# Cross-attention and mixture-of-experts kernel: rank constants loaded ahead of the up weights, roots of late batches between the row scatters, and a new order of the front part

## The diff under test

Three things. SyncE issues the load of the small constants `m16` (rank matrices) before the four loads of the up weights instead of after them. The table `FRONT` has new numbers, so every engine has another order in the front part: `prev` of batch 0 (the first rank matmul, which needs `m16`) moves from ahead of the second transpose to behind the first transposed softmax, `rstd_x` of batches 2 and 3 falls between scatters of batches 1 and 2, all eight scatters of batch 0 come ahead of those of batch 1, and `rstd0` of batch 3 moves behind `rstd_x` of batch 0. `queries` gets a wait of its own for its transposed rows, as it may now come ahead of `scores` of the same batch.

```diff
 FRONT = dict(
-    t_x=(8.2, 10.0, 16.5, 19.7),
-    xt=(9.3, 12.6, 17.6, 21.5),
-    s=(11.3, 13.9, 18.7, 22.5),
-    q=(12.3, 14.9, 32.3, 41.8),
-    stats=(4.6, 7.7, 9.3, 10.8),
-    rstd0=(6.3, 9.4, 16.0, 17.3),
-    std=(7.4, 10.5, 17.0, 18.3),
-    mask=(12.3, 14.8, 19.6, 25.2),
-    exp=(14.1, 20.0, 23.1, 27.0),
+    t_x=(8.2, 10.1, 15.9, 19.1),
+    xt=(9.4, 11.3, 18.0, 21.2),
+    s=(11.3, 16.9, 22.1, 24.2),
+    q=(12.4, 14.2, 27.0, 41.3),
+    stats=(4.6, 7.7, 9.2, 10.8),
+    rstd0=(6.3, 9.4, 10.9, 26.9),
+    std=(7.4, 10.5, 12.0, 28.0),
+    mask=(12.3, 17.8, 24.6, 30.0),
+    exp=(14.0, 19.8, 26.1, 31.5),
...
-    router=(27.3, 30.8, 39.8, 48.2),
-    stats2=(23.5, 28.3, 37.7, 46.9),
-    rstd_x=(25.2, 30.0, 42.7, 68.6),
-    shift2=(26.5, 32.6, 44.6, 69.8),
-    xn=(28.4, 32.9, 45.0, 70.1),
-    choose=(29.8, 32.7, 41.5, 50.5),
-    prev=(9.5, 36.3, 45.3, 53.8),
-    rank=(33.9, 36.6, 45.8, 54.4),
-    pos=(35.5, 37.3, 46.5, 55.1),
-    hi=(10.0, 11.2, 11.8, 13.4, 15.6, 18.1, 18.8, 31.4),
-    lo=(10.9, 12.6, 14.3, 19.7, 21.4, 23.1, 32.3, 34.0),
-    total=(38.3, 55.7),
-    list=(39.3, 56.4),
-    spread=(41.5, 58.6),
-    wlist=(44.3, 59.1),
+    router=(25.3, 35.9, 46.9, 50.5),
+    stats2=(23.1, 33.7, 42.1, 47.5),
+    rstd_x=(25.9, 35.8, 44.7, 55.0),
+    shift2=(27.1, 37.0, 45.9, 56.2),
+    xn=(27.6, 37.3, 46.2, 56.5),
+    choose=(27.2, 37.8, 49.1, 52.4),
+    prev=(18.4, 32.7, 49.6, 55.8),
+    rank=(30.2, 40.8, 52.2, 56.6),
+    pos=(31.3, 41.7, 55.2, 57.2),
+    hi=(10.0, 11.8, 12.6, 13.3, 15.5, 17.3, 18.5, 22.9),
+    lo=(12.2, 13.9, 15.7, 17.4, 19.1, 20.8, 22.5, 24.2),
+    total=(43.0, 57.9),
+    list=(43.7, 58.5),
+    spread=(46.5, 60.7),
+    wlist=(51.9, 61.3),
...
-    d0=(36.2, 38.8, 58.1, 71.9),
-    d1=(37.5, 40.1, 59.4, 73.2),
-    d2=(50.2, 41.4, 60.8, 74.5),
...
-    d7=(56.8, 49.0, 67.3, 81.2),
-    set_s=(9.1,),
-    set_v=(9.2,),
+    d0=(31.9, 43.5, 56.0, 66.5),
+    d1=(33.2, 45.8, 57.3, 67.9),
+    d2=(34.6, 47.1, 58.6, 69.2),
...
+    d7=(42.1, 53.7, 65.2, 75.8),
+    set_s=(9.3,),
+    set_v=(9.4,),
...
                 sp.dma_start(xg[n][:], tiles_in(x, n)).then_inc(x_in[n], 16)
+            sp.dma_start(m16[:], small).then_inc(s["small_in"], 16)
             for n in range(B):
                 part = slice(n * E // B, (n + 1) * E // B)
                 sp.dma_start(up_sb[:, part], up_t[:, part]).then_inc(up_in[n], 16)
-            sp.dma_start(m16[:], small).then_inc(s["small_in"], 16)
             sp.dma_start(ctx_sb[:], ctx).then_inc(s["ctx_in"], 16)
...
             def queries(n):
 
+                pe.wait_ge(s["tr_sb"], tr_turn["x", n] + 1)
                 if n < 2:
                     pe.wait_ge(s["wi_c_sb"], 1)
                 else:
```

More of the change, by code:

```diff
@@ L74 @@
-    t_x1=(24.5, 28.8, 37.4, 46.4),
-    x1t=(26.4, 30.0, 38.5, 47.5),
-    router=(27.3, 30.8, 39.8, 48.2),
-    stats2=(23.5, 28.3, 37.7, 46.9),
-    rstd_x=(25.2, 30.0, 42.7, 68.6),
-    shift2=(26.5, 32.6, 44.6, 69.8),
-    xn=(28.4, 32.9, 45.0, 70.1),
-    choose=(29.8, 32.7, 41.5, 50.5),
-    prev=(9.5, 36.3, 45.3, 53.8),
-    rank=(33.9, 36.6, 45.8, 54.4),
-    pos=(35.5, 37.3, 46.5, 55.1),
-    hi=(10.0, 11.2, 11.8, 13.4, 15.6, 18.1, 18.8, 31.4),
-    lo=(10.9, 12.6, 14.3, 19.7, 21.4, 23.1, 32.3, 34.0),
@@ L87 @@
-    total=(38.3, 55.7),
-    list=(39.3, 56.4),
-    spread=(41.5, 58.6),
-    wlist=(44.3, 59.1),
-    setup=(6.1,),
-    d0=(36.2, 38.8, 58.1, 71.9),
-    d1=(37.5, 40.1, 59.4, 73.2),
-    d2=(50.2, 41.4, 60.8, 74.5),
[L95 to L98, removed]
-    d7=(56.8, 49.0, 67.3, 81.2),
-    set_s=(9.1,),
-    set_v=(9.2,),
+    t_x=(8.2, 10.1, 15.9, 19.1),
+    xt=(9.4, 11.3, 18.0, 21.2),
+    s=(11.3, 16.9, 22.1, 24.2),
@@ new lines @@
+    q=(12.4, 14.2, 27.0, 41.3),
[4 more added lines that the diff above has]
+    exp=(14.0, 19.8, 26.1, 31.5),
+    f=(15.7, 21.4, 31.7, 35.2),
+    soft=(16.2, 21.8, 32.9, 35.6),
+    t_pr=(18.0, 28.7, 34.8, 37.6),
+    pt=(19.2, 30.0, 36.7, 38.9),
+    pv=(20.1, 30.7, 38.7, 44.5),
+    res=(22.0, 32.6, 40.7, 46.4),
+    t_x1=(23.2, 33.8, 43.5, 48.6),
+    x1t=(24.4, 35.0, 44.7, 49.8),
+    router=(25.3, 35.9, 46.9, 50.5),
@@ L102 @@
+    setup=(6.1,),
+    d0=(31.9, 43.5, 56.0, 66.5),
+    d1=(33.2, 45.8, 57.3, 67.9),
+    d2=(34.6, 47.1, 58.6, 69.2),
+    d3=(36.9, 48.4, 59.9, 70.5),
+    d4=(38.2, 49.7, 61.3, 71.8),
+    d5=(39.5, 51.0, 62.6, 73.1),
+    d6=(40.8, 52.4, 63.9, 74.5),
+    d7=(42.1, 53.7, 65.2, 75.8),
+    set_s=(9.3,),
+    set_v=(9.4,),
     set_s_sb=(10.7,),
```

## The computation

```python
# x: (4, 512, 128), ctx: (4, 77, 128), 8 experts, hidden 352, the best 2 taken
def L0_xattn(v, k, q, wi, mask):
    q, k, v = q @ wi, k @ wi, v @ wi
    scores = where(mask, q @ k.T / sqrt(128), -1e10)
    return q + softmax(scores) @ v

def L0_ffn(x, norm_scale, w_router, w_up, w_down):
    xn = rms_norm(x, norm_scale)
    scores = einsum('bsd,ed->bse', xn, w_router)
    _, ids = top_k(scores, 2)
    c = take_along_axis(softmax(scores), ids)
    val, gate = split(einsum('bsd,ehd->bseh', xn, w_up), 2)
    y = einsum('bseh,edh->bsed', val * silu(gate), w_down)
    return sum(take_along_axis(y, ids) * c) + x

x = x + L0_xattn(ctx, ctx, layernorm(x), wi, mask)
x = x + L0_ffn(layernorm(x), ...)
x = x + L1_xattn(layernorm(x), ctx, ...)     # relu(x W) relu(ctx W) scores, softmax, @ ctx
x = x + L1_ffn(layernorm(x), ...)            # sigmoid gate times relu(k)^2 @ W_v
```

## The kernel as it stood

| | before |
|---|---|
| median of 3 runs | 235.73 us (234.54 to 237.36) |
| profiled execution, own time | 235.71 us |
| its span in the trace | 233.9 us |
| TensorE (PE) busy | 183.3 us, 78% |
| VectorE (DVE) busy | 149.5 us, 64% |
| GpSimd (POOL) busy | 114.7 us, 49% |
| ScalarE (ACT) busy | 113.0 us, 48% |
| 32 scatters into `slots` (L473), 969 ns each | 31.0 us |
| granted TensorE clock, mean | 0.839 |

### Its profile

One profiled execution on the slowest core, in us unless ns is written; L12 is line 12 of the kernel. 1 busy time (PEld: TensorE's weight loads), 2 busy tenths in 40 slices (PEclk: granted clock), 3 DMA queues, 4 the chain that ended last, 5 costly groups with the idle time before them and its releaser, 6 DMA issues.

```text
span 233.9 us, 4413 instructions
## 1 busy us (share of the span) xinstructions
PE 183.3 (78%) x1254; PEld 164.1 (70%) x1254; DVE 149.5 (64%) x589; ACT 113.0 (48%) x302; POOL 114.7 (49%) x136
## 2 busy tenths in 40 slices
PE   3609596968522089999999999999799678999971
PEld 2509485868420079889999999999688346788751
DVE  1742488996660047878788787777507976457942
ACT  2153699332100236555565777776300488555450
POOL 1486323468777677536885444444411211134380
PEclk9955957555555559999999999999999999589997
DMA  6998000011113424233222221210024400000023
GB/s 166 365 359 280 0 3 3 0 34 50 47 57 83 99 70 99 84 79 84 53 65 78 61 69 57 72 45 27 34 94 153 137 0 3 0 1 3 0 71 108
DMA packets 16304, 18.08 MB, mean 77 GB/s; under 512 B 2412, under 2 KB 13805, under 8 KB 16266
## 3 DMA queue, kind: packets, MB, share of 16 engines
q1 hardware_dynamic: 14010, 13.12, 19.6%
q0 software_dynamic: 2272, 4.69, 5.8%
HBM read 12.07 MB, written 6.73 MB: 80 GB/s over the span
## 4 chain that ended last, share of the span: by engine, by line
PE 48%; DVE 15%; DMA 9%; POOL 8%; SPq 7%; ACT 6%; issue 6%; DVEq 0%; POOLq 0%
PE bank L709 10%; POOL slots L473 7%; PE bank L700 5%; PE bank L692 5%; DMA m<-in_small 4%; PE bank L694 4%; PE bank L693 4%; PE bank L561 3%; PE bank L585 2%; PE bank L762 2%; DVE xg L1269 2%; SPq L400 2%; DMA yb<-y_rows 2%; SPq L399 2%; PE bank L681 1%
## 5 line engine op out<-in xcount | busy, mean ns | idle before, releaser
L489 POOL DMA_INDIRECT y_rows<-ys,dst_row x39 | 37.6, 965 | 34.7 <-DVE ys L1224 32.3
L473 POOL DMA_INDIRECT slots<-xr,pos x32 | 31.0, 969 | 14.6 <-issue 8.7
L692 PE MATMUL bank<-up_hi,rows_hi 128*128 x78 | 29.4, 377 | 8.2 <-DVE rows_lo L1217 8.1
L709 PE MATMUL bank<-down_sb,hid_t 128*128 (+1 forms) x234 | 32.7, 276 | 1.3 <-ACT hid_t L923 1.3
L434 POOL TENSOR_TENSOR rstd<-ve,power 128x4 f32<-128x4 f32 x16 | 16.8, 1053 | 31.9 <-DVE ve L1041 31.8
L709 PEld LDWEIGHTS bank<-down_sb,hid_t 128*128 128x128 f32 (+1 forms) x234 | 29.2, 191 | 2.5 <-issue 1.8
L923 ACT ACTIVATE hid_t<-bank 128x384 f32<-128x384 f32 x39 | 19.2, 492 | 16.3 <-PE bank L700 15.9
L693 PE MATMUL bank<-up_sb,rows_hi 128*128 x78 | 25.8, 331 | 0.0
L694 PE MATMUL bank<-up_hi,rows_lo 128*128 x78 | 25.8, 331 | 0.0
L919 ACT ACTIVATE xk<-bank 128x352 f32<-128x352 f32 x39 | 18.1, 463 | 15.7 <-PE bank L694 14.3
L1224 DVE COPY ys<-bank 128x128 f32<-128x128 f32 x39 | 11.3, 291 | 16.7 <-PE bank L709 16.7
(11 more groups left out here) (180 smaller groups left out, 409.2 us busy)
## 6 DMA issues: line engine op xcount, KB each, us to landing
up_sb<-in_up_t SPq DMA_DIRECT2D x4, 704.0 KB, 8.3
xb<-slots SPq DMA_DIRECT2D x39, 65.0 KB, 1.9
yb<-y_rows SPq DMA_DIRECT2D x4, 512.0 KB, 3.9
xg<-in_x SPq DMA_DIRECT2D x4, 256.0 KB, 4.9
down_sb<-in_down_t SPq DMA_DIRECT2D x1, 1024.0 KB, 12.8
out_rows<-xh SPq DMA_DIRECT2D x4, 256.0 KB, 2.3
y_rows<-ys,dst_row POOLq DMA_INDIRECT x39, 2.2
slots<-in_spare_rows SPq DMA_DIRECT2D x8, 65.0 KB
```

The lines of the kernel that those rows point to most:

```text
L473: pool.indirect_dma_start(out=slots_dram, out_offset=bass.IndirectOffsetOnAxis(ap=pos[:, n, at:at + 1], axis=0), in_=xr[n][:, t, :], in_of ...
L489: pool.indirect_dma_start(out=y_dram, out_offset=bass.IndirectOffsetOnAxis(ap=dst_row[:, b:b + 1], axis=0), in_=ys[b % RING][:], in_offset ...
L692: mm(dst[:, 0:H], rows_hi[par][:], w_hi, start=True, stop=False)
L709: last = mm(ht_bank[par][:, HP:HP + D], hid_t[par][0:kk, c * P:(c + 1) * P], down_sb[0:kk, c, bass.ds(e, 1), :].rearrange("p o c -> p (o c)"),
```

## Expected

The prediction took the latency of the front part as the bound. Block 9 at about 86.5 against 99.91, with the same work behind it, made 13.4 us less: 222.5 us, 8 in 10 between 219 and 228.

## Measured

The kernel now needs 6.3% less time.

| | before | after |
|---|---|---|
| median | 235.46 us (234.54 to 237.36, 4 runs) | 221.46 us (219.56 to 224.16, 4 runs) |
| ratio, 95% interval | | 0.937 (0.928 to 0.946) |
| span of the profiled execution | 233.9 us | 222.4 us |
| first scatter into `slots` | 47.84 us | 36.12 us |
| root of batch 3 | 79.12 us | 58.35 us |

The kernel became 14.0 us faster. The profiled execution of the changed kernel is the slowest of the four, 224.16 us, 2.7 us over the median, so the traces differ by only 11.5 us: 14.3 us are gained at block 9, of which 1.7 us are lost again up to the end of the blocks and 1.1 us behind them.

A forecast was written before the change was run, and what follows sets the result against it.

The forecast's parts named there:

- The stall of TensorE at the first rank matmul goes away, but scores of batch 0 are held to 13.3 us by ScalarE: Front part: TensorE's 7.99 us stall goes; ScalarE's up weight copy precedes the score factor, so scores start near 13.3, not 18.9.
- First scatter at 36.5 us: GpSimd's first row scatter: planned at 31.9 in the new table, plus about 4.5 us lag, giving 36.5 instead of 47.84.
- 32 scatters and three roots as one full train of 45 us: GpSimd: 32 scatters at 1.26 us, three roots at 1.2 and 1 us of waiting end near 81.5, ten earlier.
- The root of batch 3 among the scatters lets the blocks begin near 68 us: GpSimd's root of batch 3 comes near 60, so expert blocks begin near 68, soon after the last list, fifteen earlier.
- Block 9 is held by the landing of the last scatters, and the stores of spare rows are off the path: Before block 9: scatters' end 81.5, plus 2.2 to land and 2.8 to load, gives 86.5; spare stores start 14 us earlier.
- Work behind block 9 is the same: After block 9, the rest of the kernel was claimed to take the same work as before, with no gain or loss.

## Looking back

### Why the prediction was right, and where its steps were not

The forecast was 222.5 us with a range of 219 to 228; the change took the kernel from 235.5 to 221.5 us. **The main cause is the new order of the front part.** With the new order and the old place of the load, the kernel took 221.50 us (233.8 for the kernel before on the same chip), and the traces show no gain from the load beside it. With the load moved alone, in the old order, it took 231.92 us against 233.8; with the load and the root of batch 3 moved, but the rest of the old order, 228.75 us against 234.9.

At block 9, the first block of the second list, the parts nearly add up. It came 14.3 us earlier (99.91 to 85.57). Of this, 10.6 us are SyncE's first load of a block, which waits until the scatters of batches 0 and 1 have landed (the first scatter came 11.7 us earlier), and 3.8 us are the root of batch 3, which in the kernel before held back SyncE's ninth load, and with it the spare stores behind it. The kernels in between agree: block 9 came 5.1 us earlier with the load alone, 3.7 us with the root alone and 9.3 us with both; the rest of the order gave the other 5.1.

Point by point:

- **The stall of TensorE at the first rank matmul goes away, but scores of batch 0 are held to 13.3 us by ScalarE: right.** They started at 13.76, behind a wait of 4.17 us for the score factor, instead of 18.9. With the load of the constants left last they started at 13.20: the forecast left out that the load moved ahead delays the up weights by one place of SyncE. It also left open which of the two edits removes the stall. Either does: the constants loaded early, or the rank matmul moved behind the first transposed softmax (22.12 us in the changed kernel, 19.95 with the order alone), when the constants had landed (17.9 us before) even as the last load.
- **First scatter at 36.5 us: the time was near (36.12), in part by luck.** The forecast added a lag of 4.5 us to the planned 31.9. Its own numbers give another: of the 11.6 us by which the old order lagged its table, 7.6 were there at the scores, which leaves 4.0, and the scores at 13.3 lag their new plan of 11.3 by 2.0, together 6.0 and a scatter at 37.9. Measured were 2.5 us at the scores and 1.8 behind them; the new order removed delays between the root of batch 0 and its positions that the forecast did not name (below).
- **32 scatters and three roots as one full train of 45 us: right within 1.5 us.** It took 43.5 us. The microsecond of waiting for late positions that the sum had in it did not occur, so the train ended at 79.57 and not at 81.5.
- **The root of batch 3 among the scatters lets the blocks begin near 68 us: right (67.28).** Put back behind batch 2's scatters, with all else changed, the blocks began at 72.97, block 9 came 4.2 us later and the kernel took 228.07 us, 6.6 more.
- **Block 9 is held by the landing of the last scatters, and the stores of spare rows are off the path: wrong.** The time of block 9 was near (86.5 forecast, 85.57 measured) because errors met that cancel: the scatters ended 1.9 us earlier than forecast, and the true gate came later than they did. That gate was SyncE: nine loads of blocks about 1.2 us apart up to 70.4, then eight spare stores about 1.3 us apart, the last one issued at 80.68 and landed at 82.76. With three of the eight issued by ScalarE, SyncE asked for block 9 at 80.98 instead of 83.69, TensorE did not wait, and the kernel took 217.70 us. The forecast dropped the stores because they start 14 us earlier than before; by that figure the last one, which before landed at 97.19, lands at 83.2, only half a microsecond ahead of the 83.7 at which it had the last scatter land. A close race was taken as decided. The forecast also counted 2.2 us of landing from the end of the last scatter, while the trace shows that much from a scatter's start (57.37 to 59.54 for the last of batch 1); counted so, the last one landed near 80.8, an estimate, 2 us ahead of the last store.
- **Work behind block 9 is the same: wrong in the profiled execution, open for the others.** From block 9 to the end of the experts it took 69.43 us before and 71.18 us after. TensorE had waited 1.99 us for block 9 instead of 0.82, the granted clock of the next 10 us was 0.83 instead of 1.00, and 64 matmuls were done in them instead of 77. With only the order changed, where it waited 0.93 us, this stretch took 69.50 us at a clock of 1.00; with three spare stores on ScalarE and no wait it took 69.53 us. But this execution of the changed kernel was its slowest. The medians differ by 14.0 us where block 9 moved by 14.3, so the loss behind block 9 can have been small in the others, which have no trace.

The clock also explains a part of why the root alone gave nothing. The root of batch 3 moved alone brought block 9 forward by 3.7 us and the kernel took 234.59 us against 233.8. Its blocks started 7.7 us earlier and then waited 4.31 us for the first rows of the second list; the clock of the 10 us behind the wait was 0.75, and 2.2 us were given back. So the gains add up at block 9 and not in the time of the whole kernel.

The last part of the kernel, behind the experts, took between 63.3 and 67.5 us in the eight traces with the same instructions, in the main longer where the granted clock was lower (63.33 us at 0.96, 65.65 us at 0.89, 67.46 us at 0.87); what sets the clock there was not tested.

The rest of the order is worth 5.1 us at block 9, as the first scatter comes 6.2 us earlier (36.12 against 42.36 with load and root moved) while one more root (1.05 us) lies among the first sixteen scatters. The root of batch 0 runs at nearly the same time in both (29.36 and 29.70), so the difference arises on VectorE behind it. The choice of experts for batch 0 begins at 31.45 instead of 33.85. It takes 2.6 instead of 5.1 us, because in the old order two of its products meet GpSimd's subtractions of up weights, which in the new order are over by 29.2. And in the old order the choice for batch 1 (2.6 us) comes ahead of the positions of batch 0, where the new one has only a softmax step of 1.4 us. This is read from the traces; none of the three steps was tried alone. The products in the kernel before, and then in the changed one:

```profile
40.48 3.30 POOL L462 TENSOR_TENSOR up_sb<-up_sb,up_hi 128x704 fp32r<-128x704 f32 x2
40.89 1.31 DVE L1121 TENSOR_TENSOR eq<-sc,top 128x32 f32<-128x32 f32 x1
42.24 1.59 DVE L1122 TENSOR_TENSOR eq<-eq,cst 128x32 f32<-128x32 f32 x1
```
```profile
33.01 0.19 DVE L1122 TENSOR_TENSOR eq<-sc,top 128x32 f32<-128x32 f32 x1
33.24 0.19 DVE L1123 TENSOR_TENSOR eq<-eq,cst 128x32 f32<-128x32 f32 x1
```

One such cost in the chain of batch 0 is the same before and after. VectorE's 4-element product of `rinv` and `std`, which takes 0.16 us elsewhere, took 1.31 us before and 1.45 us after, both times while GpSimd subtracted up weights. The timeline of the changed kernel:

```profile
15.39 6.58 POOL L462 TENSOR_TENSOR up_sb<-up_sb,up_hi 128x704 fp32r<-128x704 f32 x4 [0.35 <-ACT up_hi L896]
...
18.91 1.45 DVE L1077 TENSOR_TENSOR rinv<-rinv,std 128x4 f32<-128x4 f32 x1
...
25.45 0.16 DVE L1077 TENSOR_TENSOR rinv<-rinv,std 128x4 f32<-128x4 f32 x1
```

By the Trainium skill, page "SBUF — State Buffer", section "Who interferes with whom", a VectorE instruction with two inputs in SBUF contends with a GpSimd instruction that reads SBUF, and the second to issue blocks until the first is done. The trace agrees: the long one of these products lies inside GpSimd's run from 15.39 to 21.97, whose four subtractions take 1.65 us each, and ends near the end of the third; the short one at 25.45 starts 0.1 us before the end of another run (22.27 to 25.57).

### What to carry to other kernels

When a stage gets earlier, add up the serial issues of every queue that gates the next stage, and not only the transfers: here eight stores about 1.3 us apart on one queue held the path, and moving three of them to an idle queue brought block 9 forward by 2.7 us and the kernel to 217.7 us. Where two candidates for a gate land within half a microsecond of each other in a forecast, keep both. A DMA that lands late can be cured by loading it early or by using it late; look which one the new order does already before the other is credited. A new wait on TensorE can cost more than itself: here waits of 1.99 to 4.71 us ahead of block 9 were followed by a lower clock and another 1.2 to 2.2 us, waits under 1 us were not. Keep two-input products of a critical chain on VectorE away from GpSimd's long subtractions: two of them took 2.9 us instead of 0.4.

### What the runs showed of the hardware that was not expected

In the 10 us behind TensorE's wait for block 9 the granted clock was 1.00 in the five traces in which that wait was 0.94 us or less, and there the stretch from block 9 to the end of the experts took 69.4 to 69.8 us. It was 0.83 after 1.99 us, 0.75 after 4.31 us and 0.85 after 4.71 us, and the stretch took 71.2, 71.7 and 70.6 us; so the cost did not grow with the wait. At the lower level, 1.2 GHz, the six matmuls of one down projection took 1.49 us instead of 0.83 to 0.86.
